# A decoder layer in fp32: context keys stored whole, bias in four passes, another order of steps, idle matmuls in other places

## What was changed

The keys of the context go to HBM in one store in place of four, and the values as well; the HBM tensors have the batch element inside the row, so that each load takes pieces of rows. The bias is added to the residual two tiles of 128 tokens at a time in place of all eight (four in the last batch element) in one instruction. PICKS is another string; only its first lines are shown here. The idle matmuls come from a table by step: 14 at the beginning (ahead of the first q and k and of a vx step), and 62 in the last batch element in place of 102 there. Ahead of them TensorE waits until the bank was cleared and copied out. The maximum over the normed input also waits for the one before it.

```diff
--- before.py
+++ after.py
@@ -264,7 +264,7 @@
 
 def context_steps():
     return [("kx", c) for c in range(CC)] + [("vx", b) for b in range(B)] + \
-           [("ckeep", t) for t in range(TERMS)] + [("cstore", b) for b in range(B)]
+           [("ckeep", t) for t in range(TERMS)] + [("cstore",)]
 
 
 def weight_steps():
@@ -306,25 +306,25 @@
 
 
 PICKS = (
-    "pppppppkppppppkkvppqqkkmpmmpppmmmpmmppppqqmmmmmmqqsssmssmmsrsqqmmsvmssmvsmmvvvmmpmmvssmmssmssmssmqvmssmv"
-    "rmmsssmmsssmvmsmsssmvmsssmvmsssmmqvsmmqpmmmvvvpkmssmssmsvsssvspmsqmvsqmvsmssmvsmsvmsssmpvskmmsssvssmmssq"
...
-    "ddcddccdxxdyxccwwddddxxddxwdxdddddwddxdyyxwwxxxwyyyyyywwwyyy")
+    "ppppppppppkkkkpppkvppqqmmpppmmpmmpmmppppkqqqqkmmmmmmsmsssmsmsmvmsssmsmmvsmmvvvkkmmpmvmsssmssmssmsmqqvmss"
+    "smsmvmmvmssmsmssmssmsmvmsssmksmvmssmvsvmqqmmmqvmvvqssmsssmsmsspvssmmvskmvssmmssvvmsssmvsmmssspvsspmmsssp"
...
+    "ccwcccdxccwwwwdxxxxdddddddddddxxwwxdddwwwyyyyyywwwxxyyyyy")
 
 ORDER = order_of(PICKS)
 
@@ -378,17 +378,10 @@
 XMAXES, RSTORES, TSTORES = one_of("xmax"), one_of("rstore"), one_of("tstore")
 
 
-def fillers(s):
-
-    kind, last = s[0], B - 1
-    if kind in ("yT", "o", "xT", "q") and s[2] == last:
-        return {("yT", 0, last, 0, 0): 4, ("o", 0, last, 0): 4, ("o", 0, last, 1): 2, ("xT", 1, last, 0, 0): 5,
-                ("q", 1, last, 0, 0): 3, ("xT", 1, last, 0, 1): 24, ("q", 1, last, 0, 1): 2, ("xT", 2, last, 0, 0): 2, ("xT", 2, last, 0, 1): 20}.get(s, 0)
-    if kind == "mT" and s[1:3] == (1, last):
-        return 6 if s[3] < 2 and s[4] == 0 else 0
-    if kind in ("xs1", "xs2", "xy", "xyN") and s[1] == last:
-        return 2 if kind == "xy" else 1 if kind == "xs1" and s[3] % 2 == 0 else 0
-    return 0
+IDLE = {
+    ("q", 0, 0, 0, 0): 4, ("k", 0, 0, 0, 0): 5, ("vx", 2): 5, ("yT", 0, 3, 0, 0): 4, ("o", 0, 3, 0): 2,
+    ("o", 0, 3, 1): 2, ("xT", 1, 3, 0, 0): 6, ("q", 1, 3, 0, 0): 2, ("xT", 1, 3, 0, 1): 11, ("q", 1, 3, 0, 1): 2,
+    ("mT", 1, 3, 0, 0): 9, ("mT", 1, 3, 1, 0): 5, ("yT", 1, 3, 0, 1): 3, ("o", 1, 3, 1): 2, ("xT", 2, 3, 0, 1): 14,}
 
 
 def run_layers(nc, m, w):
@@ -471,7 +464,7 @@
         qk_in, rest_in, small_in = sem("qk_in"), sem("rest_in"), sem("small_in")
         bias_in = sem("bias_in")
         ident_done, mask_done, ones_done = sem("ident_done"), sem("mask_done"), sem("ones_done")
-        zeroed, ones_in = sem("zeroed"), sem("ones_in")
+        zeroed, ones_in, cleared = sem("zeroed"), sem("ones_in"), sem("cleared")
         xhi, xrem, xmid, xlow = sem("xhi"), sem("xrem"), sem("xmid"), sem("xlow")
         xstacked, ctx_kept = sem("xstacked"), sem("ctx_kept")
         ffn_in = sem("ffn_in")
@@ -573,13 +566,11 @@
                             sp.dma_start(xk_stack[D * term:D * term + D, GH * g:GH * g + GH, :],
                                          xk_parts[c][K_TERM[term]][64 * (g % 2):64 * (g % 2) + 64, :]).then_inc(xstacked, 16)
                 if s[0] == "cstore":
-                    b = s[1]
-                    if b == 0:
-                        sp.wait_ge(xstacked, 16 * G * TERMS)
-                        sp.wait_ge(ones_in, 32)
-                    sp.wait_ge(*d_emptied(("vx", b)))
-                    sp.dma_start(m.xk_hbm[b], xk_stack[:, :, S * b:S * b + S]).then_inc(ctx_kept, 16)
-                    sp.dma_start(m.xv_hbm[b], xv_all[:, b, :, :]).then_inc(ctx_kept, 16)
+                    sp.wait_ge(xstacked, 16 * G * TERMS)
+                    sp.wait_ge(ones_in, 32)
+                    sp.dma_start(m.xk_hbm, xk_stack).then_inc(ctx_kept, 16)
+                    sp.wait_ge(*d_emptied(("vx", B - 1)))
+                    sp.dma_start(m.xv_hbm, xv_all).then_inc(ctx_kept, 16)
                 if s[0] == "wload":
                     sp.wait_ge(multiplied, PROBS.total)
                     for n, name in enumerate(("w_gate", "w_up")):
@@ -590,11 +581,11 @@
                 if s[0] == "cload":
                     b = s[1]
                     if b == 0:
-                        sp.wait_ge(ctx_kept, 16 * 2 * B)
+                        sp.wait_ge(ctx_kept, 16 * 2)
                     else:
                         sp.wait_ge(a_full, A_STEPS.upto(("xy", b - 1, G - 1, 1)))
-                    sp.dma_start(xk_now[:], m.xk_hbm[b]).then_inc(ctx_in, 16)
-                    sp.dma_start(xv_now[:], m.xv_hbm[b]).then_inc(ctx_in, 16)
+                    sp.dma_start(xk_now[:], m.xk_hbm[:, :, S * b:S * b + S]).then_inc(ctx_in, 16)
+                    sp.dma_start(xv_now[:], m.xv_hbm[:, b]).then_inc(ctx_in, 16)
                 if s[0] == "stack":
                     _, n, which, half = s
                     (b, g, _), slot = HOLDS[n][0], n % 2
@@ -688,9 +679,10 @@
                         pool.wait_ge(r_in, 16 * RLOADS.upto(("rload", b)))
                     else:
                         pool.wait_ge(normed, NORMS.upto(("ln", 1, b, "apply", 2 * halves(part)[-1] + 1)))
-                    rows = res[:, tiles(part), :]
-                    bias = m.bias_f[(1, 3)[layer]][:, :].unsqueeze(1).to_broadcast([P, 4 * len(halves(part)), C])
-                    nc.gpsimd.tensor_tensor(rows, rows, bias, ALU.add).then_inc(biased, 1)
+                    for n in range(tiles(part).start, tiles(part).stop, 2):
+                        last = nc.gpsimd.tensor_tensor(res[:, n:n + 2, :], res[:, n:n + 2, :],
+                                                       m.bias_f[(1, 3)[layer]][:, :].unsqueeze(1).to_broadcast([P, 2, C]), ALU.add)
+                    last.then_inc(biased, 1)
                 if s in MASKS.index:
                     _, b, g, u, _ = s
                     tile = probs[PROBS.place(("pv", b, g, u)) % 2][:, :, 0:P]
@@ -716,7 +708,7 @@
                     if s[0] in ("xT", "yT") and s[3:] == (0, 0) and TSTORES.latest(s, lambda x: x[1] != s[2]):
                         act.wait_ge(t_stored, 16 * TSTORES.latest(s, lambda x: x[1] != s[2]))
                     if s[0] == "q" and s[1:] == (1, 0, 0, 0):
-                        act.wait_ge(ctx_kept, 16 * 2 * B)
+                        act.wait_ge(ctx_kept, 16 * 2)
                     act.wait_ge(a_full, A_STEPS.upto(s))
                 if s[0] == "kx":
                     c = s[1]
@@ -825,9 +817,13 @@
 
             pe.wait_ge(ident_done, 2)
             for s in ORDER:
-
-                for _ in range(fillers(s)):
-                    nc.tensor.matmul(psum[:, 7, :], m.identb[:], m.mask[:, 0:HALF], start=True, stop=True)
+                if s in IDLE:
+                    pe.wait_ge(mask_done, 1)
+                    pe.wait_ge(cleared, 1)
+                    if KEEPS.latest(s, lambda x: True):
+                        pe.wait_ge(y_kept, KEEPS.latest(s, lambda x: True))
+                    for _ in range(IDLE[s]):
+                        nc.tensor.matmul(psum[:, 7, :], m.identb[:], m.mask[:, 0:HALF], start=True, stop=True)
                 if s[0] == "kx":
                     c = s[1]
                     if c == 0:
@@ -1067,7 +1063,7 @@
                                                        ALU.subtract, ALU.mult)
                     last.then_inc(normed, 1)
 
-            nc.vector.memset(psum[:, 7, :], 0.0)
+            nc.vector.memset(psum[:, 7, :], 0.0).then_inc(cleared, 1)
             nc.vector.memset(v_sb[:, :, :, D:VW], 1.0)
             nc.vector.memset(xv_all[:, :, :, D:2 * D], 1.0)
             for s in ORDER:
@@ -1177,6 +1173,8 @@
                 if s[0] == "xmax":
                     _, b, part = s
                     dve.wait_ge(normed, NORMS.upto(("ln", 2, b, "apply", 2 * halves(part)[-1] + 1)))
+                    if XMAXES.place(s):
+                        dve.wait_ge(xmax_done, XMAXES.place(s))
                     link(nc.vector.tensor_reduce(bmax[:], xn[:, tiles(part), :], AX.XY, ALU.max, apply_absolute_value=True))
                     link(nc.vector.tensor_tensor(m.xmax[:], m.xmax[:], bmax[:], ALU.max))
                     nc.vector.memset(bmax[:], 0.0).then_inc(xmax_done, 1)
@@ -1524,8 +1522,8 @@
         m.clips = keep("clips", [P, 2])
         m.psum = whole.enter_context(nc.psum_tensor("psum", [P, 8, HALF], F32))
         m.xnT = keep("xnT", [P, CC, T])
-        m.xk_hbm = nc.dram_tensor("xk_hbm", (B, ROWS + SHIFT_ROWS, H, S), BF16).ap()
-        m.xv_hbm = nc.dram_tensor("xv_hbm", (B, S, H, 2 * D), F32).ap()
+        m.xk_hbm = nc.dram_tensor("xk_hbm", (ROWS + SHIFT_ROWS, H, B * S), BF16).ap()
+        m.xv_hbm = nc.dram_tensor("xv_hbm", (S, B, H, 2 * D), F32).ap()
         m.resid_hbm = out
         m.normT_hbm = nc.dram_tensor("normT_hbm", (2 * B, P, CC, HALF), F32).ap()
         with ExitStack() as layers:
```

More of the change, by code:

```diff
@@ L308 @@
 PICKS = (
-    "pppppppkppppppkkvppqqkkmpmmpppmmmpmmppppqqmmmmmmqqsssmssmmsrsqqmmsvmssmvsmmvvvmmpmmvssmmssmssmssmqvmssmv"
-    "rmmsssmmsssmvmsmsssmvmsssmvmsssmmqvsmmqpmmmvvvpkmssmssmsvsssvspmsqmvsqmvsmssmvsmsvmsssmpvskmmsssvssmmssq"
-    "vsmsmsppmsvsssmmsppvvssmmmmsqpmvvvmssmsmsssvssvqsspvspmmpmvsmssmvsmssmvpmmssvssmmssvsssmvssmmssskkvsmssm"
```

(25 more changed lines are left out.)

## The program it belongs to

```python
def attention(x, kv, ...):          # self: kv is x, with a causal mask; cross: kv is the context
    q, k, v = heads(x @ Wq.T + bq), heads(kv @ Wk.T + bk), heads(kv @ Wv.T + bv)
    attn = softmax(einsum('bhqd,bhkd->bhqk', q, k) / 4)
    return merge(einsum('bhqk,bhkd->bhqd', attn, v)) @ Wo.T + bo

def ffn(x):
    xq = act_fake_quant(x, clip_x)
    gate = xq @ weight_fake_quant(w_gate).T
    up = xq @ weight_fake_quant(w_up).T
    h = act_fake_quant(silu(gate) * up, clip_down)
    return h @ weight_fake_quant(w_down).T

x = x + attention(layernorm(x), layernorm(x))
x = x + attention(layernorm(x), ctx)
x = x + ffn(layernorm(x))
```

## Baseline

| | before |
|---|---|
| median of 3 runs | 990.91 us (985.55 to 995.07) |
| profiled execution, span | 989.7 us |
| TensorE busy | 906.5 us (92%) |
| VectorE busy | 708.9 us (72%) |
| ScalarE busy | 602.1 us (61%) |
| GpSimd busy | 312.7 us (32%) |
| DMA, mean | 74 GB/s |

### Its profile

The page is one execution under the profiler, slowest core; times in us unless marked ns, Lnnn a source line. Parts: engine busy times, 40 slices in busy tenths (PEclk is TensorE's granted clock), DMA queues, the critical chain, the costliest instruction groups (busy, mean ns, idle before and its releaser), DMA issues. The chain is left out here.

```text
span 989.7 us, 17256 instructions
## 1 busy us (share of the span) xinstructions
PE 906.5 (92%) x6014; PEld 442.7 (45%) x6014; DVE 708.9 (72%) x1466; ACT 602.1 (61%) x1121; POOL 312.7 (32%) x348
## 2 busy tenths in 40 slices
PE   4788899999999989999999999999999989989976
PEld 2424343446444624364435433554343554543344
DVE  3788875767866792877767747678675548687987
ACT  2233477764667577646677566366688734647975
POOL 1242216420331216521422056223421123303633
PEclk9877999999999999999999999999999999998999
DMA  5240111334222151111221304112210162114009
GB/s 163 93 130 8 52 54 59 75 79 49 89 73 86 36 167 51 62 33 36 95 85 31 128 25 116 49 33 76 91 64 3 43 189 87 46 43 159 13 1 191
DMA packets 83568, 73.42 MB, mean 74 GB/s; under 512 B 19244, under 2 KB 79788, under 8 KB 83484
## 3 DMA queue, kind: packets, MB, share of 16 engines
q1 hardware_dynamic: 78540, 68.58, 22.8%
q0 software_dynamic: 4256, 3.21, 2.5%
q10 hardware_dynamic: 688, 0.53, 0.2%
HBM read 19.81 MB, written 13.13 MB: 33 GB/s over the span
## 5 line engine op out<-in xcount | busy, mean ns | idle before, releaser
L777 ACT ACTIVATE probs<-psum 128x512 f32<-128x512 f32 (+1 forms) x608 | 314.7, 577 | 184.9 <-PE psum L972 181.7
L1144 DVE CUSTOM_DVE_ANT_0 junk<-psum,mask 128x640 bf16<-128x640 f32 (+3 forms) x256 | 253.4, 1022 | 62.8 <-PE psum L936 61.1
L698 POOL TENSOR_SCALAR_AFFINE_SELECT probs<-probs 128x512 f32<-128x512 f32 x128 | 81.3, 637 | 396.2 <-ACT probs L777 395.9
L972 PE MATMUL psum<-q_stack,k_stack 98*128 98x512 bf16 (+3 forms) x768 | 189.3, 332 | 7.5 <-DMA q_stack<-max_rows 3.4
L997 PE MATMUL psum<-probs,v_sb 128*17 128x512 f32 (+3 forms) x1536 | 160.2, 496 | 3.8 <-POOL probs L698 3.4
L1140 DVE TENSOR_REDUCE rowmax<-psum 128x4 f32<-128x512 f32 (+2 forms) x96 | 97.6, 1045 | 64.5 <-PE psum L930 64.1
L936 PE MATMUL psum<-k_stack,q_stack 96*128 96x512 bf16 (+3 forms) x512 | 129.0, 345 | 7.0 <-DVE rowmax L1144 4.7
L972 PEld LDWEIGHTS psum<-q_stack,k_stack 98*128 98x128 bf16 x768 | 63.1, 98 | 137.5 <-ACT probs L777 80.6
L896 PE MATMUL psum<-xnT,wT 128*128 128x512 f32 x192 | 91.4, 607 | 0.6 <-ACT xnT L742 0.3
L821 PE MATMUL psum<-wT,xnT 128*128 128x256 f32 x384 | 87.2, 384 | 0.5 <-ACT xnT L742 0.3
L821 PEld LDWEIGHTS psum<-wT,xnT 128*128 128x128 f32 x384 | 73.1, 193 | 12.5 <-ACT xnT L742 1.4
(11 more groups left out here) (182 smaller groups left out, 1246.8 us busy)
## 6 DMA issues: line engine op xcount, KB each, us to landing
q_stack<-q_parts SPq DMA_DIRECT2D x192, 64.0 KB, 2.6
k_stack<-k_parts SPq DMA_DIRECT2D x192, 64.0 KB, 2.6
xq_stack<-xq_parts SPq DMA_DIRECT2D x168, 64.0 KB, 2.6
xn<-in_x SPq DMA_DIRECT2D x8, 512.0 KB, 4.9
res<-in_x SPq DMA_DIRECT2D x4, 1024.0 KB, 6.9
out<-res SPq DMA_DIRECT2D x8, 512.0 KB, 2.9
normT_hbm<-xnT SPq DMA_DIRECT2D x6, 512.0 KB, 3.5
xf<-normT_hbm SPq DMA_DIRECT2D x6, 512.0 KB, 3.6
```

Source lines behind the costliest of these rows:

```text
L698: nc.gpsimd.affine_select(out=tile, in_=tile, compare_op=ALU.is_ge, fill=0.0, base=0, pattern=[[0, GH], [1, P]], channel_multiplier=-1).th ...
L777: nc.scalar.activation(probs[n % 2][:, heads * k:heads * k + heads, 0:cols], bank_a(s)[:, 0:heads * cols].rearrange("p (h n) -> p h n", h= ...
L972: last = nc.tensor.matmul(bank[:, cols * n:cols * n + cols], k_stack[:, slot, h, P * j:P * j + P], q_stack[:, slot, half, h, q0 - HALF * h ...
L1144: nc.vector.tensor_tensor_reduce(out=junk[D_STEPS.place(s) % 2][:, 0:keys], in0=bank_d(s)[:, 0:keys], in1=m.mask[:, T - keys:T], scale=1.0 ...
```

## On the chip

New time over old: 0.9851, so faster.

The changed kernel takes 974.33 us (median of 4 runs, 970.89 to 979.75) against 990.05 us (985.55 to 995.07): a ratio of 0.9851, with a 95% interval of 0.9807 to 0.9895. It is 15.7 us faster where 11 were forecast, and inside the forecast range of 966 to 995. The profiled execution of the changed kernel spans 969.0 us, 20.7 less than the one before.

What follows compares the result with a forecast made beforehand. The prediction took TensorE to bound the kernel, busy 906.5 of 989.7 us. Its terms (3 us tail, 4 us early clock, 4 us new order, 0 for store and bias) summed to 11, so 991 less 11 gave 980 us, range 966 to 995.

Steps and rivals of the forecast that it cites:

- the start: From 0 to 100 us: early idle matmuls and earlier context steps may avert part of the clock's dip; counted 4 us.
- the fewer idle matmuls: Tail: keeping 62 of 102 idle matmuls frees about 10 us of TensorE time, of which 3 us counted.
- the order of the rest: Outside the ends: new order takes back some of 7.8, 4.7 and 4.0 us of row maxima waits; counted 4 us.
- the loss is at the two ends: TensorE busy only 72 us from 0 to 100 us; tail has 102 idle matmuls worth 26.5 us.
- what full clock from 25 to 100 us would save: Start: granted clock is 0.80 to 0.86 there; the work at full clock would save about 12 us.
- the waits for the layernorm: In the tail's term: these waits, 20.1 us in all, stay; freed idle matmul time mostly only filled them.
- the store: Whole key store takes six of eight stores off SyncE's queue but cuts four loads into short pieces; counted 0.
- the bias in four passes: On idle GpSimd: bias, 4.5 us in one pass, costs the same in four; counted 0.
- The way to the slower side: Tail clock falls some 25 us more, short-piece loads hold up cross scores: about 1003 us; slower by over 1%: 0.12.

## Looking back

### Why the prediction was right

The main cause of the outcome is the order of the first steps, up to about 100 us. With only the first 208 of some 1,930 steps put in the new order, and store, bias and idle matmuls as before, the kernel took 977.92 us in place of 989.56, which is 11.6 of the 15.7 us (the interval of that run is 5.2 to 16.0 us, so the share isn't exact). In the traces the changed kernel is 18.8 us ahead by equal useful TensorE work after the first 97 us, and this is nearly all of its 20.7 us; only 1.9 us come in the 870 us that follow. With only the first 40 steps moved the kernel took 983.17 in place of 990.41 us and was 8.8 us ahead at the same point.

The order acts in two ways. TensorE's idle time up to there falls from 30.6 to 18.5 us: the first q and k projections no longer stand behind a context step that waits for its transfer, two more context value steps fill what were 3.8 us of waiting for the second half's layernorm, and the first scores follow its transposes at once. And TensorE ran at the low clock for 27.3 us of the old start and for 6.8 us of the new one, the first 20 us left out, of which the clock column says nothing reliable. The clock's part was shown alone: with idle matmuls in the waits of the old order and no useful step moved, the low clock fell to the same 6.8 us and the kernel took 985.90 in place of 990.41 us, 4.5 us, or 7.2 us in the trace. The Trainium skill, TensorE: Matmul & The Clock Gate (Terms), gives the penalty of low-clock time as half of it at half rate; by that page 20.5 us less would be worth about 10.3 us, an estimate. The trace's 7.2 us is less, and is what decides here; it has the idle matmuls' own time in it. Between two traces of the new start, without and with the 14 early idle matmuls, 6.8 us less of low clock went with 3.2 us less to the same work, so there the traces agree with about half, though the clock also rose 2.7 us sooner at the start in the second.

That the sum came as near as it did is partly luck. Of its 11 us, 4 were for the start, 3 for the fewer idle matmuls and 4 for the order of the rest; in the traces these were 18.8, -1.7 and 1.6 us, with 2.0 us more in the feed-forward part.

Point by point:

- The prediction said that TensorE bounds the kernel, the middle is full, the loss is at the two ends. This was right. Both middles are busy at 96% (472.4 of 489.8 us, 469.5 of 488.2), and the middle gave 1.6 us. Its figure for what full clock from 25 to 100 us would save, 12 us, is 11.3 by its own working (five sixths of 13.5).
- The prediction said that the early idle matmuls and the earlier context steps may avert part of the clock's dip, 4 us. The size of the clock's part was right (4.5 us), and its source half wrong. The changed kernel without the 14 early idle matmuls took 973.35 us, as fast as with them, and the old order with them alone took 993.82 against 989.56 us, 4.3 us more. The waits at which the clock fell lie after 28 us, behind all but the last five of the idle matmuls; moving the useful steps shortened them.
- The prediction said that the waits for the layernorm, 20.1 us in all, stay. This was wrong. They fell to 14.5 us, and the one of the second half at the start from 3.8 to 0.8 us, where the new order puts two context value steps. The sum had no term for waits that moved steps fill, only 4 us for the clock; the start gave 11.6 us in time.
- The prediction said that 40 fewer idle matmuls in the tail are worth 3 us. No gain is seen. The stretch with the last batch element took 287.8 us in place of 286.1 for the same work. The idle matmuls take 10.3 us less there (26.5 to 16.2), but TensorE's busy time fell by only 2.3 us, with 17.1 us of low clock in place of 0.4, and its idle time rose by 4.1 us, with a new wait of 4.6 us for VectorE's scaling of cross-attention values. In the two other traces with this tail, without the 14 early idle matmuls and with the old store, the low clock there was 27.3 and 20.8 us and the stretch took 289.1 and 290.0 us; with the old tail it was 0.0 to 6.8 us and 286.1 to 289.7 us. No run changed the idle matmuls of the tail without its order, so which of the two brings the low clock is open.
- The prediction said that the new order takes back 4 us of the waits for row maxima. The three sums went from 7.8, 4.7 and 4.0 to 6.1, 3.6 and 0.4 us, 6.4 us less, of which 4.6 lie before the same work at the start is done (9.8 to 5.2 us). So it is mostly the start again and not the rest.
- The prediction said that the store is worth 0. This stays open. The changed kernel with store, loads and bias as before took 976.59 us, within the spread of the changed kernel's own runs (970.89 to 979.75 us). Its trace shows eight stores, there set one behind the other, blocking SyncE's queue, one issue for 5.85 us, and a wait of 6.2 us of TensorE for the row maxima's transfer, which the one store does not cause; in the kernel before they stood in pairs, with issues of 0.79 to 2.34 us, so the wait tells what the new order would suffer with eight stores together, and not what was saved. The 4.1 us between 11.6 and 15.7 could be this, or nothing: single times of the two kernels overlap (974.88 to 983.38 and 970.89 to 979.75 us).
- The prediction said that the bias in four passes costs the same. In the traces all bias instructions take 36.4 us of GpSimd before and 39.6 after, on an engine busy for a third of the span. The store and the bias were never timed apart.
- The way to the slower side was that the clock falls for some 25 us more in the tail, for about 12 us more time. The fall did set in, 17.1 us of low clock in place of 0.4, but the stretch is only 1.7 us longer, and the feed-forward part behind it has 3.0 us of low clock in place of 9.4 and is 2.0 us shorter. No list of TensorE's waits shows one for the loads in short pieces.

The context key step that waits ahead of q looks like the obvious fault, since TensorE's longest transfer wait stands there. Moved alone it gave 987.09 against 987.91 us, nothing clear of noise: the layernorm's wait behind it and the low clock stayed.

### What to carry to other kernels

Compare two orders by equal work and not by equal time; it shows at once in which stretch a lead arises, here the first tenth. But one execution differs from another by some us in the same stretch, so a small lead is read beside several traces. Where an engine starts with few independent chains, move useful steps with no chain of their own, such as a context's projections, into its waits before idle work is put there. In the old order idle matmuls helped where they stood in the waits (4.5 us) and not where nine of 14 stood ahead of the first q and k (4.3 us slower, for a reason that no run shows). And a wait taken away alone may be worth nothing: look for what ends last behind it.

### What the runs showed of the hardware

The clock column says 1.00 for the first 25 us, but the first matmuls run as slowly as at the low clock. The changed kernel:

```profile
10.98 1.94 PE L880 MATMUL psum<-ident,xn 128*128 128x128 f32 x8 [10.98 <-DVE xn L1062]
12.72 1.52 PE L826 MATMUL psum<-mask,identb 128*128 128x512 bf16 x4
14.07 1.88 PE L892 MATMUL psum<-xnT,wT 128*128 128x512 f32 x4
15.79 1.24 PE L826 MATMUL psum<-mask,identb 128*128 128x512 bf16 x5
16.86 1.88 PE L892 MATMUL psum<-xnT,wT 128*128 128x512 f32 x4
...
29.47 1.10 PE L880 MATMUL psum<-ident,xn 128*128 128x128 f32 x8 [0.83 <-DVE xn L1062]
```

The same eight transposes take 1.94 us at 11 us and 1.10 us at 29 us, both with 1.00 in the column; at 32 us of the kernel before, where the column says 0.50, they take 1.97 us. The eight fp32 q and k matmuls of 512 columns that follow take 6.43 us in the old order with the context key step moved and 6.26 us in the new start without idle matmuls, 4.76 us behind the context step in the kernel before, and 1.88 us for each four, 3.76 in all, when idle matmuls stand ahead of each four. The traces' own records of the clock say why: the first record is a rise to 1.00, at 20.8 us in the kernel before, 19.0 us in the new start without idle matmuls and 13.7 us in the changed kernel, and the column counts all time ahead of it as 1.00. So the column can't be trusted for the first 20 us, and the 27.3 and 6.8 us of low clock leave that time out; until 11 us TensorE has no work in either kernel. The nine idle matmuls bought 2.5 us here and cost 2.8 us of their own, which fits with the kernel being as fast without them. The second surprise is that, in the changed kernel with the old store, the issue of one store on SyncE's queue took 5.85 us among seven others of short pieces, in place of 0.9 us, and that a transfer of 16 KB issued meanwhile by GpSimd took 10.0 us to land, in place of 3.5.
